# Causal attention on eight cores: chunk 0's keys placed pair by pair, pair 1's maxima behind tile Z0, and all queries through DRAM

**Profile.** How to read it: one execution, slowest core, us unless ns; L and a number is a source line. 1 busy time by engine, 2 the same in 40 slices (tenths; PEclk the granted TensorE clock), 3 DMA queues, 4 the chain that set the end, 5 groups by cost and what they waited for, 6 DMA issues and landing times. The chain is left out here.

```text
span 174.6 us, 3457 instructions; the slowest of 8 cores (170.4 to 174.6 us)
## 1 busy us (share of the span) xinstructions
PE 159.3 (91%) x1306; PEld 121.2 (69%) x1306; DVE 124.6 (71%) x335; ACT 82.2 (47%) x144; POOL 65.7 (38%) x63
## 2 busy tenths in 40 slices
PE   7589999989989999959888999999999999999970
PEld 2268887974867888848665777777777767778640
DVE  0687889999689875617399879797987969750143
ACT  3264544234536103600646556566566787657300
POOL 6167287134976603686404285700002222000002
PEclk9999999999999999996999999999999999999999
DMA  6999863016579999999999999900000000000003
GB/s 176 237 315 239 296 212 148 6 60 240 180 162 218 137 159 254 200 236 145 241 275 246 216 201 304 201 10 4 0 4 0 6 0 0 4 0 0 4 0 120
DMA packets 10511, 23.81 MB, mean 136 GB/s; under 512 B 1536, under 2 KB 1536, under 8 KB 9984
## 3 DMA queue, kind: packets, MB, share of 16 engines
q1 hardware_dynamic: 9824, 19.94, 47.5%
q0 software_dynamic: 384, 3.15, 8.3%
q10 hardware_dynamic: 288, 0.52, 1.3%
HBM read 14.69 MB, written 4.72 MB: 111 GB/s over the span
## 5 line engine op out<-in xcount | busy, mean ns | idle before, releaser
L607 ACT ACTIVATE p_region<-psum 128x1024 f32<-128x1024 f32 (+1 forms) x48 | 37.5, 812 | 27.1 <-PE psum L769 27.1
L974 DVE CUSTOM_DVE_ANT_0 psum<-psum,causal 128x512 f32<-128x512 f32 x64 | 38.5, 643 | 0.2 <-PE psum L733 0.2
L696 PE MATMUL psum<-region_k,xT 128*128 128x512 f32 x96 | 25.5, 419 | 0.0
L696 PE MATMUL psum<-region_v,xT 128*128 128x512 f32 x96 | 23.9, 399 | 0.0
L458 POOL TENSOR_TENSOR p_region<-full,p_region 128x512 fp32r<-128x512 f32 x12 | 15.6, 1314 | 21.5 <-DVE full L949 19.0
L696 PEld LDWEIGHTS psum<-region_k,xT 128*128 128x128 f32 x96 | 18.7, 201 | 4.1
L696 PEld LDWEIGHTS psum<-region_v,xT 128*128 128x128 f32 x96 | 17.7, 188 | 3.9
L794 PE MATMUL psum<-p_region,v_all 128*17 128x96 f32 (+7 forms) x512 | 20.2, 288 | 0.0
L794 PEld LDWEIGHTS psum<-p_region,v_all 128*17 128x17 f32 x512 | 12.2, 97 | 7.9 <-issue 1.3
L978 DVE TENSOR_REDUCE top<-psum 128x1 f32<-128x512 f32 x16 | 11.0, 689 | 8.7 <-PE psum L733 8.7
L519 POOL TENSOR_TENSOR wo_split<-wo_raw,wo_split 128x512 fp32r<-128x512 f32 x4 | 5.1, 1283 | 30.7 <-ACT wo_split L647 30.7
(11 more groups left out here) (111 smaller groups left out, 318.4 us busy)
## 6 DMA issues: line engine op xcount, KB each, us to landing
k_scratch<-p_region SPq DMA_DIRECT2D x12, 256.0 KB, 2.8
xt<-x_keys SPq DMA_DIRECT2D x8, 256.0 KB, 6.2
qbd<-p_region SPq DMA_DIRECT2D x5, 256.0 KB, 9.1
w_raw<-w_v SPq DMA_DIRECT2D x1, 1024.0 KB, 10.2
w_raw<-w_q SPq DMA_DIRECT2D x1, 1024.0 KB, 6.1
w_raw<-w_z SPq DMA_DIRECT2D x1, 1024.0 KB, 5.0
qbd<-aux_q POOLq DMA_DIRECT2D x4, 256.0 KB, 9.9
q_scratch<-p_region SPq DMA_DIRECT2D x4, 256.0 KB, 11.7
```

Source lines behind the costliest of these rows:

```text
L607: act.activation(prob[n % NPROB][:, EXP_AT[e]:EXP_AT[e] + EXP_COLS[e]], src, ACT.Exp).then_inc(exp_done, 1)
L696: mm = pe.matmul(dst, xT[:, a, c, tokens], w_split[which][:, w, c, :], start=(j == 0 and c == 0), stop=(j == 2 and c == DC - 1))
L974: return v.tensor_tensor_reduce(src[:, cols], src[:, cols], causal[:, 2 * GK - w:2 * GK], 1.0, MASKED, ALU.add, ALU.max, t[:, 0, m:m + 1])
```

**Starting point.**

| | us |
|---|---|
| median of 3 runs | 177.09 (176.75 to 177.16) |
| the profiled execution's own time | 176.42 |
| its span, slowest core (core 0) | 174.6 |
| spans of cores 0 to 7 | 174.6, 174.3, 172.5, 170.4, 172.5, 170.6, 170.9, 173.6 |
| mean granted clock, cores 0 to 7 | 0.988, 0.999, 0.977, 0.987, 0.995, 0.999, 0.988, 0.976 |
| PE, DVE, ACT, POOL busy on core 0 | 159.3, 124.6, 82.2, 65.7 |
| direct placement of chunk 0's keys, core 0, 3 of 256 KB: median from issue to landing | 8.2 |
| low part of unit 8 (chunk 0's second half of keys) done by POOL, core 0 | 69.5 |
| VectorE on pair 0's five maxima, core 0 | 78.61 to 82.14 |

**Task.**

```python
xn = layernorm(x)                              # x: (2, 1024, 512)
q, k, v = split(clip(xn @ w_qkv.T, -8, 8))
q, k = layernorm(q) * q_w + q_b, layernorm(k) * k_w + k_b
scores = q @ k.T * 16 ** -0.5                  # 32 heads of 16
probs = softmax(where(causal, scores + slope * (key - query), -inf))
s = (probs @ v) @ w_out.T
g = silu(xn @ W.T + bias + lora(xn))
out = x + s * g
```

**Change tried.** Stage one runs pair 0's maxima directly after V6, then Z0, then pair 1's maxima (N0 to N4), then Z1 and V7; pair 1's maxima leave PLAN. Chunk 0's second half of keys is placed by twelve DMAs of 64 KB, one pair at a time, each pair with a semaphore of its own, instead of three of 256 KB for all four pairs. The queries of chunks 0 and 1 are stored to DRAM and loaded back, as those of chunks 2 and 3 already were.

```diff
--- before.py
+++ after.py
@@ -43,7 +43,7 @@
 
 
 K_FROM, K_COPY, Q_COPY = QUAD, 2 * QUAD, 3 * QUAD
-K_DIRECT, Q_DIRECT = (0, 1), (0, 1)
+K_DIRECT, Q_DIRECT = (0, 1), ()
 
 
 def k_slots(c):
@@ -94,7 +94,7 @@
 
 
 STAGE1 = ("X0 X1 K0 X2 K1 X3 K2 X4 K3 V0 X5 V1 Q0 X6 T00 V2 X7 T01 W0 W1 W2 W3 Q1 K4 T10 K5 T11 K6 K7 V3 V4 T20 V5 T21 "
-          "V6 Z0 M0 M1 M2 M3 M4 Z1 V7").split()
+          "V6 M0 M1 M2 M3 M4 Z0 N0 N1 N2 N3 N4 Z1 V7").split()
 JOBS = [x for x in STAGE1 if x[0] in "KVQZW"]
 JOB_BANKS = 4
 WARM_UP = 10
@@ -104,7 +104,7 @@
 VECTOR1 = ("a0 A0 r0 b0 a1 A1 w0 r1 b1 c0 w1 c1 a2 A2 a3 A3 r2 b2 eK0 r3 b3 gK0 GK0 c2 a4 A4 RK0 nK0 r4 b4 c3 eK1 gK1 a5 GK1 A5 eK2 RK1 nK1 c4 "
            "gK2 r5 b5 GK2 a6 A6 eK3 RK2 nK2 c5 gK3 r6 b6 GK3 eV0 a7 RK3 nK3 A7 eV1 r7 b7 l0 eQ0 gQ0 "
            "f0 c6 f1 GQ0 RQ0 nQ0 eV2 c7 f2 f3 eW0 eW1 eW2 eW3 eQ1 gQ1 GQ1 RQ1 nQ1 eK4 gK4 f4 GK4 f5 RK4 nK4 eK5 gK5 f6 GK5 f7 RK5 nK5 "
-           "eK6 gK6 GK6 RK6 nK6 eK7 gK7 GK7 RK7 nK7 eV3 eV4 f8 f9 eV5 f10 f11 eV6 eZ0 M0 M1 M2 M3 M4 eZ1 eV7").split()
+           "eK6 gK6 GK6 RK6 nK6 eK7 gK7 GK7 RK7 nK7 eV3 eV4 f8 f9 eV5 f10 f11 eV6 M0 M1 M2 M3 M4 eZ0 N0 N1 N2 N3 N4 eZ1 eV7").split()
 
 
 SCALAR1 = ("x0 k0 x1 k1 h0 k2 k3 h1 x2 x3 v0 v1 sK0 h2 x4 h3 v2 v3 sK1 q0 x5 q1 h4 sK2 q2 q3 x6 h5 sK3 x7 h6 t0 t1 sQ0 h7 t2 t3 "
@@ -127,8 +127,7 @@
 
     maxima = lambda n, *jobs: [("max", n, k) for k in jobs if n < PAIRS]
 
-    plan = [("rows", 0, 0), ("max", 1, 0), ("max", 1, 1), ("exp", 0, 0), ("max", 1, 2), ("max", 1, 3), ("exp", 0, 1), ("max", 1, 4),
-            ("max", 2, 0), ("exp", 0, 2), ("rows", 1, 0), ("max", 2, 1), ("max", 2, 2), ("max", 2, 3), ("max", 2, 4)]
+    plan = [("rows", 0, 0)] + maxima(2, 0, 1) + [("exp", 0, 0)] + maxima(2, 2) + [("exp", 0, 1), ("rows", 1, 0)] + maxima(2, 3, 4) + [("exp", 0, 2)]
     for n in range(1, PAIRS - 1):
         first, last = n // 2, n // 2 - 1
         plan += [("exp", n, 0)] + maxima(n + 2, 0, 1) + [("exp", n, 1), ("rows", n + 1, 0)] + maxima(n + 2, 2, 3)
@@ -151,11 +150,13 @@
 
 PLAN = attend_plan()
 PV_ORDER = [4, 2, 6, 3, 5]
-RING_JOBS = [("max", 0, k) for k in range(MAX_JOBS)] + [x for x in PLAN if x[0] in ("max", "turn", "channels")]
+EARLY = [("max", n, k) for n in range(2) for k in range(MAX_JOBS)]
+EARLY_BANKS = (6, 7, 0, 1, 2)
+RING_JOBS = EARLY + [x for x in PLAN if x[0] in ("max", "turn", "channels")]
 LAST_MAX = max(i for i, x in enumerate(RING_JOBS) if x[0] == "max")
 
 
-RING_BANK = [(6, 7, 0, 1, 2)[i] if i < MAX_JOBS else 4 + (i - MAX_JOBS) % RING if i <= LAST_MAX else 4 for i in range(len(RING_JOBS))]
+RING_BANK = [EARLY_BANKS[i % MAX_JOBS] if i < len(EARLY) else 4 + (i - len(EARLY)) % RING if i <= LAST_MAX else 4 for i in range(len(RING_JOBS))]
 PV_UNITS = list(EXPS[0]) + PV_ORDER
 WO_STEPS = range(8, 8 + DC)
 
@@ -251,6 +252,7 @@
         ones_set = sem("ones_set")
         k_copied, q_copied = sem("k_copied"), sem("q_copied")
         k_direct = [sem(f"k_direct{c}") for c in K_DIRECT]
+        k_pair = [sem(f"k_pair{m}") for m in range(PC)]
         q_in = [sem(f"q_in{c}") for c in range(DC)]
         k_in = [sem(f"k_in{c}") for c in range(DC)]
         q_aux, k_aux = [sem(f"q_aux{c}") for c in range(DC)], [sem(f"k_aux{c}") for c in range(DC)]
@@ -329,6 +331,14 @@
                 def place_k(c):
                     place(2 * DC + c, k_slots(c), lambda row: kT[c][row:row + QUAD, :, D:S], k_direct[c])
 
+                def place_k_pairs(part, pairs, done):
+
+                    sp.wait_ge((t_hi, t_lo)[part], 2 * DC + 1)
+                    for m in pairs:
+                        for row, x in k_slots(0):
+                            if x == part:
+                                sp.dma_start(kT[0][row:row + QUAD, m, D:S].bitcast(F32), kT_split[m:P:PC, part, 0, :].bitcast(F32)).then_inc(done, 16)
+
                 def place_q(c):
                     place(DC + c, q_slots(c), lambda row: qbd[row:row + QUAD, c * PC:(c + 1) * PC, :], q_in[c])
 
@@ -381,20 +391,26 @@
                 sp.wait_ge(job_out, job_number("Q1") + 1)
                 load_k(0, slice(0, D), 1)
 
+                store_turned(DC)
+                store_turned(DC + 1)
                 hi, lo = split_ready("q")
                 sp.wait_ge(w_hi, hi)
                 sp.wait_ge(w_lo_p, lo)
-                place_q(0)
+                load_q(0)
+                for u in range(DC + 2, 2 * DC):
+                    store_turned(u)
                 hi, lo = split_ready("z")
                 sp.wait_ge(w_hi, hi)
                 sp.wait_ge(w_lo_p, lo)
-                place_q(1)
-                for u in range(DC + 2, 2 * DC):
-                    store_turned(u)
+                load_q(1)
 
                 sp.wait_ge(job_out, job_number("K7") + 1)
+                place_k_pairs(0, (0,), k_pair[0])
                 load_k(1, slice(0, D), 1)
-                place_k(0)
+                place_k_pairs(1, (0,), k_pair[0])
+                for m in range(1, PC):
+                    for part in range(2):
+                        place_k_pairs(part, (m,), k_pair[m])
                 place_k(1)
                 for u in range(2 * DC + 2, 3 * DC):
                     store_turned(u)
@@ -592,10 +608,16 @@
                 def exponentials(n, e):
                     b = exp_banks(n, e)
                     act.wait_ge(exp_out, EXPN * n + e + 1)
+                    if n == 0 and e == 2:
+
+                        for done in k_pair:
+                            act.wait_ge(done, k_landed(0))
                     if n == 1 and e == 0:
 
                         for c in range(DC):
-                            if c in K_DIRECT:
+                            if c == 0:
+                                continue
+                            elif c in K_DIRECT:
                                 act.wait_ge(k_direct[c], k_landed(c))
                             else:
                                 act.wait_ge(stored[0][c], 32)
@@ -635,12 +657,9 @@
                     if n % 2 == 1 and 3 <= n < PAIRS - 1:
                         take_output((n - 3) // 2)
                     exponentials(n, 1)
-                    if 0 < n < PAIRS - 1:
+                    if n < PAIRS - 1:
                         put_rows(n + 1)
                     exponentials(n, 2)
-                    if n == 0:
-
-                        put_rows(1)
                     if n in WO_STEPS:
                         c = n - WO_STEPS[0]
                         act.wait_ge(wo_in, 16)
@@ -722,12 +741,16 @@
                         pe.wait_ge(*(q_left(c) if c in Q_DIRECT else (q_in[c], 16 * len(q_slots(c)))))
                         pe.wait_ge(q_aux[c], 16)
                         pe.wait_ge(k_in[c], k_landed(c))
-                        if c in K_DIRECT:
+                        if c == 0:
+                            pe.wait_ge(k_pair[0], k_landed(c))
+                        elif c in K_DIRECT:
                             pe.wait_ge(k_direct[c], k_landed(c))
                         if c:
                             pe.wait_ge(q_copied, c)
                             pe.wait_ge(k_copied, c)
                         pe.wait_ge(k_aux[n // PC], 16)
+                    if k == 0 and 0 < n < PC:
+                        pe.wait_ge(k_pair[n], k_landed(0))
                     dst, at = ring_free(i), 0
                     for m, key, w in pieces:
                         mm = pe.matmul(dst[:, at:at + w], qbd[:, n, m * QW:(m + 1) * QW], kT[n // PC][:, n % PC, key:key + w],
@@ -738,6 +761,8 @@
                 for item in STAGE1:
                     if item[0] == "X":
                         turn_x(int(item[1:]))
+                    elif item[0] == "N":
+                        maxima(MAX_JOBS + int(item[1:]), 1, int(item[1:]))
                     elif item[0] == "M":
                         if item == "M0":
 
@@ -773,6 +798,9 @@
                 def turn_rows(n):
                     b = exp_banks(n - 1, 1) + 1
                     pe.wait_ge(m_done, n + 1)
+                    if n == 0:
+
+                        pe.wait_ge(ring_done, len(EARLY))
 
                     for m in range(QG):
                         mm = pe.matmul(bank[b][R_AUX:R_AUX + 1, m * P:(m + 1) * P], m_cols[:, n % 2, m:m + 1], ident_r[:, :],
@@ -828,7 +856,7 @@
                             mm.then_inc(projected, 1)
 
                 for kind, n, k in PLAN:
-                    if (kind, n, k) == ("max", 1, 0):
+                    if (kind, n, k) == ("max", 2, 0):
 
                         pe.wait_ge(job_taken, ALL_JOBS)
                     if kind == "max":
@@ -996,9 +1024,13 @@
                     v.wait_ge(ring_out, k + 1)
                     reduce(k, 0, k)
 
+                def second_maxima(k):
+                    v.wait_ge(ring_out, MAX_JOBS + k + 1)
+                    reduce(MAX_JOBS + k, 1, k)
+
                 by_name = {"e": take, "g": statistics, "G": moments, "R": scale, "n": normalise}
```

(6 more changed lines are left out.)

**Outcome.** New time over old: 1.0063, so slower.

| | kernel before | changed kernel |
|---|---|---|
| median, 21 runs each, us | 176.67 (174.82 to 179.50) | 177.72 (176.00 to 179.17) |
| ratio, 95% interval | | 1.0063 (1.0036 to 1.0091) |
| profiled execution, us | 176.42 | 177.17 |
| spans of cores 0 to 7 | see the table above | 173.9, 173.7, 175.1, 175.3, 174.8, 175.2, 174.7, 174.5 |

The change costs 0.63%, about 1.1 us. Ratios leave out runs in which one die's cores ran longer at a lower clock, medians are over all runs, so the two can differ in sign when they lie close.

What follows compares the result with a forecast made beforehand. It took VectorE to set the stretch from pair 1's first maximum to pair 2's row turn. Gain 1.0 less 0.9 us, net 0.1, plus 0.3 between cores, was put at about 0.3 us: 176.8 us, range 175.3 to 178.7.

Steps and rivals of the forecast that it cites:

- I take the DMA time as even: Queries through DRAM add 1 MB of stores, but at 244 GB/s against 131 GB/s for direct placements: no net DMA time.
- Pair 1's maxima in stage one gain 1.0 us: From pair 1's first maximum to pair 2's row turn, 7.8 us before: 7.8 - 5.4 - 1.4 = 1.0 us gained.
- the 5.4 estimated: Estimated us for the stretch to pair 2's row turn, set by TensorE once pair 1 is done in stage one.
- 0.9 us for the first maxima behind V6: Cost of first maxima standing directly behind V6: waiting for its copy, 0.68 us, with the handover priced at 0.9 us.
- Core 0's wait for keys is worth little, as core 1 would then be the end: Removing core 0's 1.88 us wait before the first maxima frees little: core 1's span is only 0.3 us shorter.
- The net 0.1 us: Gain on an undisturbed core: 1.0 us from pair 1's maxima moved, against 0.9 us for first maxima behind V6.
- the 0.3 us between the cores: Difference between the spans of core 0 and core 1, added to the net gain of an undisturbed core.
- The way to slower that was named: Pair 0's low key rows, issued near 69.5 us, take 8.2 us; maxima start at 77.7, not 74.3; time 178.7 us.
- the chance of 0.38: Chance given to the changed kernel being slower, against 0.41 for faster and 0.21 for the same.

**Why the prediction was wrong.**

The main cause of the measured loss (ratio 1.0063, about 1.1 us) is that the change makes four 256 KB stores of keys to DRAM late, and ScalarE has to wait for them: 1.5 to 2.9 us on every core. Two runs differ in nothing but the place of these stores. Both have pair 0's maxima behind Z0 and pair 1's behind Z1. With the stores late the kernel took 1.0124 (1.0093 to 1.0155) of the kernel before, and with the stores issued two DMAs earlier 0.9873 (0.9820 to 0.9925). In the changed kernel itself, with nothing but the stores moved, the ratio was 0.9953 (0.9909 to 0.9997), though the medians over all runs (177.10 against 176.34 us) show no gain; there a second wait, of the first maxima for keys, was left.

- **The step that failed: "I take the DMA time as even", with no term for what waits behind the new DMAs.** The bandwidth part held (274 GB/s from 56 to 60 us on core 0, where the direct placements had 131). But SyncE issues one DMA after another, and on core 3 it had no pause from 69.77 to 83.88 us. Twelve small placements took it 0.58 us each where three had stood, chunk 1's load took another 1.2 us among them, and the stores of the last key units came behind these, 6.8 us later against TensorE's work. The stores read the space that pair 1's exponentials overwrite. Counted from the end of V6's last matmul, ScalarE was free for these exponentials at 17.4 to 18.4 us, hardly later than they began before (17.3 to 17.6 us on six cores). The last store landed at 19.2 to 20.2 us, where it had been 9.7 to 18.0. With chunk 0's keys in three whole DMAs again it landed at 12.0 to 14.7 us. The prediction had priced the transfers and not the queue of issues, and had not followed the stores to their reader.
- **Pair 1's maxima in stage one gain 1.0 us: right in kind, too small.** From the first maximum behind V7 to the row turn of pair 2, 7.8 us before, TensorE takes 4.7 us, not the 5.4 estimated. With 1.3 us for the maxima moved the gain is 7.8 - 4.7 - 1.3 = 1.8 us. With both waits taken away the stretch from the end of V6 to pair 4's first maximum was 19.9 us on four cores, where undisturbed cores of the kernel before take 22.0, and the kernel took 0.9873 (0.9820 to 0.9925) of the time before.
- **0.9 us for the first maxima behind V6: right where only V6's copy is waited for, too small elsewhere.** It was 0.93 to 0.98 us on cores 4 to 7, but 1.2 to 2.0 on cores 0 to 3, where chunk 0's keys came last.
- **Core 0's wait for keys is worth little, as core 1 would then be the end.** Core 0's stretch did shorten, from 25.5 to 23.9 us. But no core was left as it was: the other seven went from about 22.0 to between 23.1 and 25.2. (The net 0.1 us and the 0.3 us between the cores make 0.4, not the 0.3 that was used; nothing hangs on it.)
- **The way to slower that was named** (the low keys land 8.2 us after issue, the maxima start at 77.7 on core 0) did not happen: on core 0 they started at 74.8, 4.7 us after the low rows' issue at 70.1. The slower outcome came another way, so the chance of 0.38 that was given to slower rested on another cause than the one found.

The terms add up core by core. The wait in front of the maxima (0.9 to 2.0 us) and TensorE's wait behind pair 1's exponentials (1.4 to 2.8 us), less the 1.8 us gained, make 1.0 to 1.9 us more than the 22.0 of an undisturbed core before. On six cores the stretch is within 0.1 us of that. On cores 5 and 6 it is 1.3 and 1.6 us longer still, and there the granted clock fell behind the wait, to 0.50 from 96.5 to 99.9 us on core 5; on core 0, where TensorE waited as long as on core 6 (2.5 and 2.4 us), it stayed at 1.00.

What stays open: why keys for the first maxima arrive with so varied a delay. At the same order of issues up to there, the last of pair 0's keys landed 0.4 to 1.7 us behind V6's end in the changed kernel and 0.4 to 2.9 us with both waits taken away. Moving the stores forward changes their issue and also takes 512 KB of transfers out from in front of them; the two were not tried apart, though the run with whole keys, which leaves those transfers in front, points to the issues. The second half of the change, queries through DRAM, was not tried apart from the rest.

**What to carry to other kernels.**

Splitting one transfer into small ones so that the first piece arrives early puts every piece in front of whatever the same engine issues next: follow the transfers behind it to their readers before counting the gain. Where a buffer's space is reused, the store that frees it is as urgent as a load. A change that brings the overwriter forward shortens the store's deadline too: with the maxima put back behind the Z tiles and the stores left late, ScalarE's wait for the stores grew to 2.8 to 3.7 us on six cores. Two waits in series have to be taken away together before the whole gain shows: here putting the maxima back alone gave 1.0124, moving the stores alone 0.9953, and both 0.9873.

**What the runs showed of the hardware.**

- An issue on SyncE took as long for a small DMA as for one four times its size: on core 3 of the changed kernel 0.58 us for a 64 KB piece of chunk 0's keys and 0.58 us for the first 256 KB placement of chunk 1's. It was not always so short: the second placement took 1.56 us. The Trainium skill, "DMA: Bandwidth & Descriptors", section "Issuing engines are not separate DMA queues", says that starting DMAs from several engines saves only the sequencer's time for starting them, usually small against the DMA itself. For one 64 KB piece the trace agrees, with 0.58 us against a median of 4.2 us from issue to landing on that core. In a row it was not small: ten of them held SyncE for 6.17 us, and those issues stand on the chain that ended last.
- Behind an idle stretch of TensorE the clock did not always fall. It stayed at 1.00 from 78 to 84 us on core 3 of the changed kernel behind 1.97 us, and was 0.72 in the same stretch on core 0 of the kernel before behind 1.88 us; with keys placed whole it was 0.77 from 75 to 90 us on core 4 behind 6.7 us.
